# fp32 projections and score stacks filled by chunk in an attention and feed-forward block: second Q in step 0, one bank for both Vs

## The chip, the cores and the metric

One Trainium2 chip, all eight cores. Sixteen batches are shared out two to a core; no core speaks to another. The metric is the time on the device of the slowest core, in microseconds, as a median over runs.

## The reference

Per batch, x is 256 tokens of 256 columns and the context 256 rows of 192. All is fp32.

```python
x = x + xattn(layernorm(x), ctx, Wq, Wk, Wv, Wo, bo)   # 16 heads of 16
x = x + ffn(layernorm(x), w_gate, w_up, w_down)        # integer weights / 127, hidden 768
# xattn: softmax((x Wq)(ctx Wk)^T / 4) (ctx Wv) per head, then Wo and bo
# ffn:   (silu(x wg^T) * (x wu^T)) wd^T
```

## The kernel before

The program is written out by hand, engine by engine, and waits on semaphores. A core has two batches (b = 0, 1) of two token tiles (t = 0, 1). Where fp32 accuracy is wanted from fp16 matmuls, an operand is split: ScalarE rounds it to fp16 (the high half), and VectorE or GpSimd takes the rest (the low half).

**Preparation.** SP loads x, wk, wq, the second context, the second x, wv with wo, and the bias; ScalarE's queue loads the first context. `ctx_high`, `weight_high` and `weight_scaled` (ScalarE) and `context_weight_low`, `weight_low` (VectorE, GpSimd) split contexts and weights. VectorE takes the statistics (`stats_of`), GpSimd adds epsilon and takes the power -0.5 (`rstd_of`, L281 and L283), VectorE normalises (`normalise`, L394), TensorE transposes (`transpose_x`, L719), and `xt_high`, `xt_low` split the transpose. TensorE projects: `project_k` (L740) and `project_v` (L753) have ten matmuls of 256 columns a batch, `project_q` (L730) twelve. It starts with ten warm-up matmuls on the identity (L945). The order is: warm-ups, first x transposed, K and Q of batch 0, K of batch 1, second x transposed, both Vs. Q of batch 1 is done in steps 0 and 1.

**Stacks.** A score matmul works on one pair of heads. Its operands lie in `k_stack` and `q_stack`: in each half of the partitions 16 rows of blanks and three slots of 16 rows, with the high and low halves of K and Q, so that one product carries all cross terms. The slots are filled by transfers from SBUF to SBUF (`place`, L216), 64 KB each, six for each stack; SP issues most of them in order. Each waits for the whole of a batch's K or Q.

**Steps.** Sixteen steps s, one for each pair of heads of both batches (`scores`). In step s TensorE computes the scores of pair s (L774), VectorE their negative maxima (`reduce_max`, L445, two an s), TensorE turns the maxima of step s-1 and adds them to Q (L788, L791), ScalarE copies that (L617), TensorE computes the scores of pair s-2 again, transposed and with the maxima in them (L808), and ScalarE takes the exponent (L623). `weigh_values` (L846, fp32) multiplies a quad of four heads by V as soon as both pairs of it are there; V is padded to 32 columns with a column of ones, so that four heads lie side by side in the array. Quads 0 to 3 are those of batch 0, 4 to 7 those of batch 1; quads 4 to 7 stand behind the last steps.

**Way out.** `back` (L859) transposes the weighed values, `divide` divides by the sum, `transpose_o` transposes again, `project_o` (L890) multiplies by Wo with six matmuls of 256 columns a tile, `residual_and_stats` adds x and takes the second statistics, `normalise_second` (L401) and `transpose_second` (L877) lead to the feed forward. GpSimd meanwhile squares and sums the feed-forward weights (`sum_squares`, L309): if one is too large for fp16, another path is taken, by a flag that TensorE reads ahead of the feed forward. The rstd of batch 0 stands behind those squares in GpSimd's order. `feed_forward` has twelve `gate_up` (L923) and the `down` products (L937), with the end of batch 1's attention between them. SP stores the four tiles.

## Time and profile before

| | us |
|---|---|
| median of 3 runs (84.72 to 85.46) | 85.44 |
| the profiled execution | 85.01 |
| its span on the slowest core (core 2) | 83.2 |
| spans of all eight cores | 80.0 to 83.2 |
| TensorE busy in that span | 70.1 |
| VectorE busy | 56.2 |
| ScalarE busy | 46.5 |
| GpSimd busy | 42.6 |

The span runs from the first to the last instruction of a core; the execution is longer by what lies around it. PE is TensorE, DVE VectorE, ACT ScalarE, POOL GpSimd, SP the queue that issues most transfers; L12 is line 12 of the kernel. The granted clock of TensorE is 1.00 at 2.4 GHz and 0.50 at 1.2 GHz. Ends of matmuls are modelled, and those in a row overlap, so a row's time is less than its count by the mean of one.

### The profile page before, as it was taken

The numbers are of one execution on the slowest core, as the hardware profiler recorded it, in microseconds if no ns is written. First come the engines' busy times: TensorE is split into PE (matmuls) and PEld (weight loads), VectorE is DVE, ScalarE is ACT, GpSimd is POOL, SyncE is SP. The second block draws the span as 40 slices with busy tenths as digits, with TensorE's granted clock in tenths as the row PEclk, the third lists the DMA queues.
The fourth block names the chain that finished last, engine by engine and source line by source line (L and its number), as shares of the span: only waits on it lengthen the run. The fifth ranks groups of instructions, "written<-read, shape, count | busy, mean of one in ns | idle before, by whom it ended". The sixth has DMA issues, their size and how long they took to land.

```text
span 83.2 us, 1620 instructions; the slowest of 8 cores (80.0 to 83.2 us)
## 1 busy us (share of the span) xinstructions
PE 70.1 (84%) x597; PEld 42.3 (51%) x597; DVE 56.2 (68%) x119; ACT 46.5 (56%) x88; POOL 42.6 (51%) x52
## 2 busy tenths in 40 slices
PE   2990399944999997999999999998999999999800
PEld 2980246513344532344344543564788877888300
DVE  4857773199304889889889999096777773495620
ACT  4405552252026398988989989939363754464300
POOL 5964485099800899999999980004003856000000
PEclk9999855598555999999999999999999999999996
DMA  0998840259799996200000000000000000030022
GB/s 2 199 253 226 209 180 2 95 150 125 80 97 155 207 201 158 66 0 8 4 0 0 4 0 8 0 0 0 4 8 0 0 0 0 0 117 15 1 67 66
DMA packets 5145, 5.63 MB, mean 68 GB/s; under 512 B 624, under 2 KB 4464, under 8 KB 5136
## 3 DMA queue, kind: packets, MB, share of 16 engines
q1 hardware_dynamic: 3520, 3.87, 18.5%
q0 software_dynamic: 1392, 1.31, 12.0%
q10 hardware_dynamic: 224, 0.33, 1.7%
q8 instruction: 6, 0.10, 0.5%
q14 instruction: 3, 0.02, 0.1%
HBM read 4.59 MB, written 0.52 MB: 61 GB/s over the span
## 4 chain that ended last, share of the span: by engine, by line
PE 60%; DVE 17%; DMA 7%; POOL 4%; ACT 4%; issue 3%; DVEq 0%; POOLq 0%; ACTq 0%
PE banks L774 10%; PE banks L923 9%; PE banks L846 7%; DMA x<-in_x 7%; PE banks L753 6%; PE banks L730 6%; PE banks L937 5%; DVE xn L394 4%; PE banks L788 3%; PE banks L740 3%; POOL rstd L283 3%; PE banks L859 3%; DVE neg_max L445 2%; PE banks L791 2%; DVE xn L401 2%
## 5 line engine op out<-in xcount | busy, mean ns | idle before, releaser
L445 DVE TENSOR_REDUCE neg_max<-banks 128x2 f16<-128x512 f32 x32 | 20.9, 693 | 6.2 <-PE banks L774 6.1
L623 ACT ACTIVATE probs<-banks 128x1024 f32<-128x1024 f32 x16 | 16.4, 1025 | 0.0
L774 PE MATMUL banks<-k_stack,q_stack 64*128 64x256 f16 x64 | 12.5, 282 | 0.8 <-DVE neg_max L445 0.8
L808 PE MATMUL banks<-q_aug,k_stack 64*128 64x256 f16 x64 | 12.1, 274 | 0.2 <-ACT q_aug L617 0.2
L309 POOL TENSOR_TENSOR w_sq<-w_sq 128x1536 f32<-128x1536 f32 (+2 forms) x4 | 9.7, 2424 | 0.3
L923 PE MATMUL banks<-xt_h,w 128*128 128x256 f16 x48 | 9.2, 273 | 0.1
L923 PE MATMUL banks<-xt_l,w 128*128 128x256 f16 x48 | 9.2, 273 | 0.0
L846 PE MATMUL banks<-probs,v_pad 128*32 128x256 f32 x128 | 9.0, 386 | 0.0
L309 POOL TENSOR_TENSOR w_sq<-w 128x1536 f32<-128x1536 f16 x3 | 8.2, 2747 | 0.2
L617 ACT ACTIVATE q_aug<-banks 128x256 f16<-128x256 f32 x16 | 6.1, 384 | 3.0 <-PE banks L791 2.9
L649 ACT ACTIVATE probs<-banks 128x256 f32<-128x256 f32 x12 | 4.6, 380 | 5.8 <-PE banks L923 5.3
L365 POOL TENSOR_TENSOR probs<-probs 128x256 f16<-128x256 f32 x6 | 4.0, 679 | 7.2 <-ACT probs L653 7.2
L774 PEld LDWEIGHTS banks<-k_stack,q_stack 64*128 64x128 f16 x64 | 3.6, 95 | 7.2 <-DVE neg_max L445 4.1
L499 DVE SCALAR_TENSOR_TENSOR probs<-banks,probs 128x256 f32<-128x256 f32 x12 | 4.8, 416 | 3.2 <-ACT probs L649 3.1
L937 PE MATMUL banks<-w,probs 128*128 128x256 f16 x48 | 6.5, 273 | 0.1
L945 PE MATMUL banks<-ident 128*128 128x128 f32 x20 | 4.6, 429 | 1.7 <-POOL ones L275 1.7
L281 POOL TENSOR_TENSOR var_eps<-mean_var,eps 128x2 f32<-128x2 f32 x4 | 1.1, 266 | 9.5 <-DVE mean_var L383 9.5
L653 ACT ACTIVATE probs<-probs 128x256 f16<-128x256 f32 x12 | 4.8, 414 | 1.7 <-DVE probs L499 1.7
L719 PE MATMUL banks<-ident,xn 128*128 128x128 f32 x8 | 1.5, 308 | 5.2 <-DVE xn L394 5.2
L945 PEld LDWEIGHTS banks<-ident 128*128 128x128 f32 x20 | 4.3, 331 | 1.7 <-POOL ones L275 1.7
L937 PEld LDWEIGHTS banks<-w,probs 128*128 128x128 f16 x48 | 4.4, 98 | 1.3 <-DVE probs L504 0.6
L923 PEld LDWEIGHTS banks<-xt_h,w 128*128 128x128 f16 x48 | 4.5, 98 | 1.1 <-issue 0.3
(107 smaller groups left out, 142.6 us busy)
## 6 DMA issues: line engine op xcount, KB each, us to landing
x<-in_x SPq DMA_DIRECT2D x2, 256.0 KB, 7.0
wvo_raw<-in_wvo SPq DMA_DIRECT2D x1, 512.0 KB, 9.4
k_stack<-k_h SPq DMA_DIRECT2D x8, 64.0 KB, 2.9
out<-x SPq DMA_DIRECT2D x4, 128.0 KB, 3.1
w<-in_wg POOLq DMA_DIRECT2D x1, 384.0 KB, 7.5
w<-in_wu POOLq DMA_DIRECT2D x1, 384.0 KB, 9.7
w<-in_wd POOLq DMA_DIRECT2D x1, 384.0 KB, 11.8
q_stack<-q_h SPq DMA_DIRECT2D x5, 64.0 KB, 2.8
```

What stands on the lines that cost most here:

```text
L309: nc.gpsimd.tensor_tensor(dst, a, b, op).then_inc(squares_done, 1)
L445: nc.vector.tensor_reduce(neg_max[s % NEG_MAXES][:, :, HALF * e], bank(MAX_BANK[e]).rearrange("q (h k) -> q h k", h=NT), AXX, ALU.max, neg ...
L617: nc.scalar.activation(q_aug[s % AUGS][:], bank(MAXIMA_BANK)[:, 0:N], ACT.Copy).then_inc(max_copied, 1)
L623: nc.scalar.activation(probs[b][:, p].rearrange("k e j q -> k e (j q)"), banks[:, first:first + 2, :], ACT.Exp).then_inc(pair_exp, 1)
L730: last = nc.tensor.matmul(bank(QP_BANK[b])[:, N * c:N * (c + 1)], w[:, k, cols], v[:, k, :], start=(n + k == 0), stop=(n == 2 and k == DK ...
L753: last = nc.tensor.matmul(bank(VP_BANK[b])[:, D * t:D * (t + 1)], v[0:rows, k, P * t:P * (t + 1)], w[0:rows, k, :], start=(n == 0), stop=( ...
L774: last = nc.tensor.matmul(bank(MAX_BANK[e])[:, N * h:N * (h + 1)], q_stack[b][half(e), p, P * h:P * (h + 1)], k_stack[b][half(e), p, :], s ...
L808: last = nc.tensor.matmul(bank(SCORE_BANK[s % 2] + e)[:, N * k:N * (k + 1)], k_stack[b][half(e), p, P * k:P * (k + 1)], q_aug[s % AUGS][ha ...
L846: last = nc.tensor.matmul(bank(PV_BANK[n])[VW * h:VW * (h + 1), 0:N], v_pad[:, NT * b + k, 4 * g + h, :], probs[b][:, 2 * g + h // 2, h % ...
L923: last = nc.tensor.matmul(bank(psum)[:, N * n:N * (n + 1)], w[:, k, P * f:P * (f + 1)], v[:, k, :], start=(m + k == 0), stop=(m == len(ter ...
L937: last = nc.tensor.matmul(bank(Y_BANK[b][t])[:, D * t:D * (t + 1)], v[:, f, P * t:P * (t + 1)], w[:, f, :], start=(m + f == 0), stop=(m == ...
L945: nc.tensor.matmul(bank(VP_BANK[0])[:, 0:P], ident[:], ident[:], start=True, stop=True)
```

## The change

Contexts, weights and transposed x stay fp32 for the projections: the splitting of them goes, and with it the scale of 16. The context's 192 rows are two chunks of 96 instead of 128 and 64. Each projection of 128 output rows is two fp32 matmuls, each of which the compiler makes two instructions. K and Q of batch 0 are rounded and stacked by chunk, a chunk being four pairs of heads: the first three transfers of each stack serve steps 0 to 3, the next three steps 4 to 7. A transfer goes to every fourth partition, in rows of 512 bytes for batch 0 and of 1 KB for batch 1, and the whole stacks are blanked first. The second V goes into step 1 and shares bank 6 with the first. Batch 0's output projection moves into steps 14 and 15, its residual and second split are done in one piece, and batch 1's last two quads and its back transposes move behind. The addition of epsilon goes from GpSimd to VectorE. The loads of the feed-forward weights wait for the first stacks. A token's partition changes (two neighbouring tokens share one), so x is loaded in rows of 2 KB.

The diff, cut to its core:

```diff
-WARM_UPS = 10
+WARM_UPS = 17
...
         def weigh_step(n, k):
 
+            if n == QUADS - 1:
+                return 2 * n + LAG + 2
             return 2 * n + LAG + 2 + k if n < QUADS else STEPS + n - QUADS
 
-        END = weigh_step(NB * QUADS - 1, NT - 1) + 1
+        END = STEPS + LAG
         TAIL = weigh_step(QUADS - 1, NT - 1) + 1
         OUT_STEP = TAIL + NT
+        PROJECT_STEP = OUT_STEP + 1
...
+        def place(queue, rows, part, r, done, chunks=slice(0, DK)):
+
+            queue.dma_start(rows[r::SLOTS, QP * chunks.start:QP * chunks.stop, :], part[:, chunks, :]).then_inc(done, 16)
...
+            stack_keys(0, slice(0, 1), 1, k_half)
+            stack_queries(0, slice(0, 1), 1, q_half)
+            stack_keys(0, slice(1, DK), DK, k_stacked[0])
+            stack_queries(0, slice(1, DK), DK, q_stacked[0])
+            stack_keys(1, slice(0, DK), DK + 1, k_stacked[1])
+            stack_queries(1, slice(0, DK), DK + 1, q_stacked[1])
...
+            rstd_of(0)
+            rstd_of(1)
             for padded in neg_max:
                 nc.gpsimd.memset(padded[:], 0.0).then_inc(pads_ready, 1)
+            pool.wait_ge(q_stacked[0], 16 * 3)
             load_weights([w[:] for w in w16], w16_loaded, 16)
-            weight_low("o")
...
+                dve.wait_ge(mv_done, n + 1)
+                nc.vector.tensor_scalar(var_eps[n][:], mean_var[n][:, :, 1], EPS, None, ALU.add).then_inc(var_done, 1)
...
             stats_of(0, 0)
-            dve.wait_ge(ctx_hi[0], 1)
-            nc.vector.tensor_tensor(ctx_l[0][:], ctx_raw[0][:], ctx_h[0][:], ALU.subtract).then_inc(ctx_lo[0], 1)
             normalise(0, 0)
-            context_weight_low("k")
-            xt_low(0, XT_BANK[0])
+            k_low(0, 0)
+            k_low(0, 1)
             dve.wait_ge(x_loaded[1], 16)
             stats_of(1, 1)
-            k_low(0)
-            q_low(0)
+            q_low(0, 0)
+            q_low(0, 1)
             normalise(1, 1)
-            context_weight_low("v")
-            k_low(1)
-            xt_low(1, XT_BANK[1])
+            second_k_low()
...
+            k_high(0, 0)
+            copy_xt(0)
+            k_high(0, 1)
+            q_high(0, 0)
+            q_high(0, 1)
+            second_k_high()
             act.wait_ge(pads_ready, 2)
             v_copy(0)
-            v_copy(1)
-            weight_high("o", w_loaded["vo"])
-            weight_scaled("o")
...
+            copy_xt(1)
...
+            exp_pair(STEPS - 1)
+            copy_pv(QUADS + 1)
+            act.wait_ge(xt2_ready, NT)
+            nc.scalar.activation(xt_h[0][:].rearrange("p k t -> p (k t)"), bank(FIRST_OUT_BANK),
+                                 ACT.Copy).then_inc(xt2_hi, NT)
+            copy_pv(QUADS + 2)
+            nc.scalar.activation(table_out[:], eps[:], ACT.Silu)
+            copy_pv(QUADS + 3)
+            gate_silu(0, 0)
...
+                for k in range(DK):
+                    last = nc.tensor.matmul(projected(QP_BANK[b], c), w_f["q"][:, k, P * c:P * (c + 1)], xt[b][:, k, :],
+                                            start=(k == 0), stop=(k == DK - 1))
...
+            project_k(0, 0)
             transpose_x(0, XT_BANK[0])
-            project_k(0)
+            project_k(0, 1)
             for c in range(DK):
                 project_q(0, c)
-            project_k(1)
+            for c in range(DK):
+                project_k(1, c)
+            project_v(0)
             transpose_x(1, XT_BANK[1])
-            for b in range(NB):
-                project_v(b)
 
             def feed_forward(split):
                 gate_up(0, 0, split)
                 for t in range(NT):
-                    transpose_o(1, t)
+                    back(1, t)
                 gate_up(0, 1, split)
...
                 scores(s)
-                if s < DK:
-                    project_q(1, s)
+                if s == 0:
+                    for c in range(DK):
+                        project_q(1, c)
+                if s == 1:
+                    project_v(1)
```

The order of TensorE's instructions in the preparation, before: the last two matmuls of the second K, the second x's transposes, and the first five of twenty matmuls of V (names are output, then the two operands; _h and _l are high and low halves, the number is the batch).

```order
L740 MATMUL banks<-ctx_h1,wk_h 128x256
L740 MATMUL banks<-ctx_l1,wk_h 128x256
L719 MATMUL banks<-ident,xn1 128x128 x4
L753 MATMUL banks<-wv_h,ctx_h0 128x256
L753 MATMUL banks<-wv_l,ctx_h0 128x256
L753 MATMUL banks<-wv_h,ctx_l0 128x256
L753 MATMUL banks<-wv_h,ctx_h0 128x256
L753 MATMUL banks<-wv_h,ctx_l0 128x256
```

The same engine now, from the first instruction on; _f marks an fp32 tile.

```order
L906 MATMUL banks<-ident 128x128 x17
L713 MATMUL banks<-ctx_f0,wk_f 128x256 x2
L691 MATMUL banks<-ident,xn0 128x128 x4
L713 MATMUL banks<-ctx_f0,wk_f 128x256 x2
L702 MATMUL banks<-xt0,wq_f 128x256 x4
L713 MATMUL banks<-ctx_f1,wk_f 128x256 x4
L725 MATMUL banks<-wv_f,ctx_f0 128x256 x4
L691 MATMUL banks<-ident,xn1 128x128 x4
L744 MATMUL banks<-k_stack0,q_stack0 128x256 x4
L702 MATMUL banks<-xt1,wq_f 128x256 x4
```

The first V stands ahead of the second x's transposes, a chunk of K ahead of the first's, and the first scores (L744) come right behind, with the second Q after them.

SP's queue, before, from the first stack transfer on (k_h0 is the high half of K of batch 0).

```order
L216 DMA k_stack0<-k_h0 16x4x512 [waits k_hi]
L216 DMA k_stack0<-k_h0 16x4x512 x3
L216 DMA k_stack0<-k_l0 16x4x512 [waits k_lo]
L216 DMA k_stack0<-k_l0 16x4x512
L216 DMA q_stack0<-q_h0 16x4x512 [waits q_hi]
L216 DMA q_stack0<-q_l0 16x4x512 [waits q_lo]
L216 DMA q_stack0<-q_l0 16x4x512
```

SP's queue now, from the same place on.

```order
L210 DMA k_stack0<-k_h0 32x4x256 [waits k_hi,queries_blank,keys_blank]
L210 DMA k_stack0<-k_h0 32x4x256
L210 DMA k_stack0<-k_l0 32x4x256 [waits k_lo]
L210 DMA q_stack0<-q_h0 32x4x256 [waits q_hi]
L210 DMA q_stack0<-q_h0 32x4x256
L210 DMA q_stack0<-q_l0 32x4x256 [waits q_lo]
L210 DMA k_stack0<-k_h0 32x4x256 [waits k_hi]
```

Six transfers stand ahead of the first score now instead of twelve (three of which went by other queues); the seventh row is the second chunk.

TensorE ahead of the feed forward, before: the last of the output projection of batch 0, the weighing of quads 5 to 7, the flag, the second transposes of batch 0, the back transposes of batch 1, the read of the flag.

```order
L890 MATMUL banks<-wo_h,ot_l0 128x256 x2
L846 MATMUL banks<-probs1,v_pad 32x256 x24
L898 MATMUL banks<-too_large,ones 1x1
L877 MATMUL banks<-ident,xn0 128x128 x4
L859 MATMUL banks<-ident,o_t1 128x128 x8
L1002 TENSOR_LOAD w_large
```

The same place now, from the weighing of quad 4 on.

```order
L816 MATMUL banks<-probs1,v_pad 32x256 x8
L778 MATMUL banks<-q_aug0,k_stack1 128x256 x4
L816 MATMUL banks<-probs1,v_pad 32x256 x8
L862 MATMUL banks<-too_large,ones16 1x1
L816 MATMUL banks<-probs1,v_pad 32x256 x8
L846 MATMUL banks<-ident,xn0 128x128 x4
L816 MATMUL banks<-probs1,v_pad 32x256 x8
L969 TENSOR_LOAD w_large
```

The output projection is gone from here, quad 6 stands between the flag and the second transposes, quad 7 behind them, and the back transposes are in the feed forward.

## Rows read from the trace of the kernel before

**Rows 1.** The chain that ended last, in order of time: start, length (us), what.

```profile
0.75 5.44 DMA x<-in_x
...
9.50 0.80 PE banks L719 x4
...
20.43 5.22 PE banks L753 x20
...
54.12 0.44 DVE x L481
...
57.25 0.42 DVE xn L401
...
59.45 1.04 PE banks L923 x8
```

**Rows 2.** Busy time by stretch, core 2: stretch, length, PE, PEld, DVE, ACT, POOL, clock, DMA.

```profile
6.30:9.50 3.20, 0.00 (x0) 0.00 (x1) 2.28 (x8) 1.96 (x4) 1.19 (x2) 1.00 0.97 246
9.90:16.70 6.80, 6.72 (x30) 3.46 (x28) 2.97 (x8) 2.31 (x4) 3.46 (x5) 0.50 0.25 89
...
20.10:25.30 5.20, 4.98 (x23) 2.10 (x23) 1.47 (x3) 1.19 (x2) 2.39 (x4) 0.50 0.95 97
27.00:50.00 23.00, 22.21 (x241) 9.42 (x239) 21.33 (x39) 19.37 (x30) 21.79 (x12) 1.00 0.31 59
59.40:78.80 19.40, 18.99 (x164) 15.70 (x164) 13.21 (x37) 9.63 (x28) 4.85 (x8) 1.00 0.05 16
```

**Rows 3.** Timeline of TensorE, core 2: start, length (us), instruction.

```profile
1.66 4.64 PE L945 MATMUL banks<-ident 128*128 128x128 f32 x20 [1.66 <-POOL ones L275]
...
54.67 2.80 PE L846 MATMUL banks<-probs,v_pad 128*32 128x256 f32 x48
```

**Rows 4.** Line 945 on core 6: duration (ns) min/median/max, first and last start.

```profile
L945 PEld LDWEIGHTS banks<-ident x20: 192/333/338, 1.7 to 5.1; 128*128 128x128 f32 x20
L945 PE MATMUL banks<-ident x20: 274/421/579, 1.7 to 5.2; 128*128 128x128 f32 x20
```

**Rows 5.** Groups of instructions by line: count, then busy us, mean ns, idle before.

```profile
L374 DVE SCALAR_TENSOR_TENSOR k_l<-banks,k_h 128x512 f16<-128x512 f32 x2 | 1.4, 691 | 1.1 <-ACT k_h L598 1.1
...
L629 ACT ACTIVATE o_t<-banks 128x256 f32<-128x256 f32 x4 | 1.4, 378 | 1.4 <-PE banks L846 1.4
...
L594 ACT ACTIVATE xt_h<-banks 128x512 f16<-128x512 f32 x2 | 1.2, 597 | 2.6 <-PE banks L719 2.6
...
L374 DVE SCALAR_TENSOR_TENSOR wk_l<-wk_raw,wk_h 128x256 f16<-128x256 f32 x1 | 0.4, 418 | 0.0
```

**Rows 6.** Timeline of SP: two issues of stack transfers in a row.

```profile
18.18 1.23 SPq L216 DMA_DIRECT2D q_stack<-q_l  x2
```

**Rows 7.** Transfers by line: count, KB each, median us from issue to landing.

```profile
k_stack<-k_h SPq DMA_DIRECT2D x8, 64.0 KB, 2.9
...
w<-in_wg POOLq DMA_DIRECT2D x1, 384.0 KB, 7.5
...
k_stack<-k_l SPq DMA_DIRECT2D x4, 64.0 KB, 5.7
```

**Rows 8.** Timeline of VectorE in the steps: first, fourth and last two steps' reductions.

```profile
26.19 1.29 DVE L445 TENSOR_REDUCE neg_max<-banks 128x2 f16<-128x512 f32 x2 [4.59 <-PE banks L774]
...
31.22 2.69 DVE L445 TENSOR_REDUCE neg_max<-banks 128x2 f16<-128x512 f32 x4
...
48.65 2.68 DVE L445 TENSOR_REDUCE neg_max<-banks 128x2 f16<-128x512 f32 x4
```

**Rows 9.** Timeline of GpSimd: first weight load, first and last of the squares.

```profile
20.21 0.72 POOL L301 DMA_DIRECT2D w<-in_wg  x1
...
31.30 5.57 POOL L309 TENSOR_TENSOR w_sq<-w 128x1536 f32<-128x1536 f16 x2
...
43.30 6.41 POOL L309 TENSOR_TENSOR w_sq<-w_sq 128x1536 f32<-128x1536 f32 x3
```

**Rows 10.** Timeline of ScalarE in the tail.

```profile
56.21 1.28 ACT L683 ACT_TABLE_LOAD   x1
```

498 lines of the change are left out of this document (218 added, 280 removed).

## The prediction

> **What bounds the kernel now.** I read the chain that ended last first, as a list in order of time [rows 1]. The reader is to see three stretches in it. From 0 to 25.3 us the core prepares: x lands at 6.2, its first half is transposed at 9.50, and the stretch ends with twenty matmuls of V in one piece, 5.22 us from 20.43, right ahead of the first score. From there to about 51 the sixteen steps of the scores run. From 54.12 (residual of the first batch) over 57.25 (its second normalisation) to 59.45 (first gate and up) lies a serial tail, and from 59.45 the feed forward.
>
> Then the busy time by stretch [rows 2]. Between 6.3 and 9.5 TensorE does nothing, and from 9.9 to 16.7 and from 20.1 to 25.3 it has the lower of its two levels, 1.2 GHz (0.50 in the row), while it is busy nearly without a gap: half of the preparation is paid at double price. In the steps (27 to 50) it has 2.4 GHz and is busy 22.2 of 23.0 us, VectorE 21.3. The feed forward is TensorE's own: 18.99 busy of 19.40. So time is to be had ahead of 25.3 and between 51 and 59.45, and the rest moves as a block.
>
> **Part 1, the start.** What goes: all splitting of context, wk, wq, wv and xt into two halves on ScalarE, VectorE and GpSimd, and the 52 fp16 matmuls of 256 columns ahead of the first score (10 + 12 + 10 + 20). What comes: 16 fp32 products of 256 columns (K 4, Q 4, second K 4, first V 4). Each is two instructions. Price at 2.4 GHz: 48 fp32 instructions of 256 columns, four of them side by side, take 2.80 us [rows 3], so 12 rounds of 0.233 us, 0.47 us a product. At 1.2 GHz: 20 warm-up instructions of 128 columns take 4.64 us [rows 3], 0.232 each, so 0.93 a product of 256 columns. These are the two ends; I take 0.47, because the warm-ups (now 17, 34 instructions, between 6 and 7.9 us, ending near 8.3) and the first K reach to where the transposes begin, so the 3.2 us of idleness after which the level fell [rows 2] is gone. On core 6 the warm-ups already sped up at their end, from 421 to 274 ns an instruction [rows 4].
>
> The Trainium skill (TensorE: Matmul & The Clock Gate, section "Weight-path perf modes — Fast Weight Load (FWL) and DoubleRow") says that the fast way of loading weights is off for fp32, which speaks against this change. On core 6 fp32 loads take 333 ns in the median [rows 4] while instructions on core 2 follow each other in 232 [rows 3], so here they lie beside the matmul before. By the rule alone each load would stand bare; that is a rival below.
>
> The times, one after the other. x is normalised near 9.2, since the variance's addition goes to VectorE (transposes at 9.50 before [rows 1]). Transposes to 9.8. ScalarE copies xt once, 0.60 [rows 5], to 10.45, while TensorE does the second chunk of K (two products, 0.93) to 10.75. Q's two chunks: 11.7 and 12.6. Second K to 14.5, first V to 16.35, second x transposed to 17.0: TensorE can score at 17.0. The other condition is the stack's first half. Q's first chunk is rounded by 12.1 (0.38 [rows 5]). Its low part stands on VectorE behind the first low K's and the second x's statistics, so 12.85 plus 0.42 [rows 5] gives 13.3. On SP it is the third of three issues of about 0.61 (two took 1.23 [rows 6]), starting at 13.4, and a stack transfer lands 2.9 us after its issue [rows 7]: 16.3. So TensorE is later by 0.7, and the first reduction starts at 17.5 instead of 26.19 [rows 8], a gain of 8.7. With packets half as long and twice as many the landing may be later; 5.7, the other row of the same size [rows 7], is the far end, and 2.9 the nearer, since at 13 us the big loads are over.
>
> **Part 2, steps 0 to 3.** Second Q (4 products, 1.9 us) stands in step 0 behind ScalarE's second copy of xt (17.65), second V (1.9) in step 1. Before, twelve fp16 matmuls of Q stood there and V did not. I get: Q to 19.55, step 1 and V to 22.2, third reduction from 22.45, fourth from 23.8, where it was 31.22 [rows 8]. The gain is now 7.4; 1.3 is given back.
>
> **Part 3, steps 4 to 15.** Same work per step. The first output projection now stands in steps 14 and 15 as fp32 (0.93 each, the first ahead of the last reductions), the weighing of the last quad moves one step forward, and one step less holds it. I charge 0.6. The last reduction ended at 51.33 (48.65 + 2.68 [rows 8]); now 51.33 - 7.4 + 0.6 = 44.5.
>
> **Part 4, the tail.** Before, 2.8 us passed between that and the residual at 54.12, since the low half of the output and its projection stood between; now the projection is done when the reduction ends. From residual to normalisation took 3.13 (54.12 to 57.25 [rows 1]); in one piece and with one GpSimd instruction less, 2.9. That gives 47.4. Here a second condition is near: GpSimd must have ended its squares of the weights. Before, their loads went out at 20.21 and the squares ran from 31.30 to 49.71 [rows 9], behind the addition of the bias. Now the loads wait for the first stacks, which land near 20.0, so they go out at the same time; the first square can start when the first weight lands (7.5 us [rows 7], 27.7), the second with the next weight. I get an end 3.45 earlier, 46.3, against variances ready at 46.5. So the two are level, and I take 47.5 for the normalisation: 9.75 earlier.
>
> From normalisation to gate and up took 2.2 (57.25 to 59.45 [rows 1]). Now TensorE first weighs the seventh quad, behind the flag (a third of the 2.80 us [rows 3], 0.9), and rounding and low half are one wide piece each (0.60 and 0.69 [rows 5]) instead of two overlapped narrow ones: 3.0. Gate and up start at 50.5, 8.95 earlier.
>
> **Part 5, the feed forward.** It now holds the second batch's eight back transposes (0.9) and fp32 output projections (1.9 for 1.3). Their wait is new: they need the last quad's copy, which ScalarE makes only behind the table load (1.28 [rows 10]). In that time TensorE has one gate and up, 0.9 us, to do, so about 0.7 us idle, and everything of the second batch comes later against it, another 0.4 at its second transposes. As TensorE has no slack there [rows 2], all counts: 0.9 + 0.6 + 0.7 + 0.4 = 2.6. Queued behind that wait are the other gate and ups, and for them ScalarE, VectorE and the down projections.
>
> **Sum.** 8.95 - 2.6 = 6.35 us. The profiled execution took 85.01 us, its span 83.2; the median of the three runs is 85.44, so it is a typical one. 85.01 - 6.35 = 78.66: 78.6 us.
>
> **Rivals.** First, the slower one: TensorE stays at 1.2 GHz through the projections. Place: the stretch from the warm-ups' end to the second V. Price: 24 products by 0.46, 11.0 us, so 78.6 + 11.0 = 89.6. It decides from 14 products on (14 by 0.46 is the whole gain). For it speaks that on core 2 two thirds of the old preparation ran at that level [rows 2]; against it that the idleness ahead of each fall is filled now. 4 in 100 slower, 3 in 100 somewhere level.
>
> Second, bare weight loads: an fp32 product whose load does not lie beside the matmul before it. The shortest load is 0.192 us [rows 4]; 48 instructions by that are 9.2, so 87.8. The pitch of 0.232 with loads of 0.333 speaks against it: 2 in 100.
>
> Third, the stack's first half lands late, 5.7 after the issue in place of 2.9: 2.8 less the 0.7 of slack, 2.1 more, 80.7. For it: more and shorter packets, and a queue that carries wv, wo and the bias ahead of them. 15 in 100.
>
> Fourth, GpSimd is the last in the tail: each microsecond by which the weights land later is one at the normalisation. With all three 2 us later it is 1.8 more, 80.4; with both this and the third, 82.5. The weights now share the transfers with the whole second stack. 15 in 100.
>
> Fifth, the feed forward hides what I charge it, 2.6 less: 76.0. 8 in 100.
>
> The forecast itself, 77.2 to 80.0: 53 in 100. A measurement of this kernel tells about 1% (0.85 us) from no change. The forecast, the third, fourth and fifth are all faster by more: 91 in 100; within 1%: a part of the first, 3; slower: the rest of it and the second, 6. The range from 76.2 to 82.6 leaves out the first two, a part of the fifth, and little at the upper end.
>
> **What would show it.** Granted clock of TensorE 1.00 from 8 to 25 us in the changed profile; if a stretch there reads 0.50, part 1 is wrong. First reduction at 17.5, released by TensorE: if a transfer releases the first score instead, the third rival holds. Fourth reduction at 23.8; last one's end at 44.5. Normalisation near 47.5, with GpSimd's last square ending within 1 us of the variances. A gap of TensorE behind the first gate and up of 0.7 us that ends with ScalarE's copy of the last quad; from gate and up to the last matmul 21.9 us instead of 19.3. It is wrong as a whole if the first reduction starts behind 22 us, or if the time is outside the range.

## The result, and the profile after

The changed kernel takes 81.8 us (median of 10 runs, 81.33 to 83.87), the kernel before 85.37 us beside it. The ratio is 0.9606, with a 95% interval from 0.956 to 0.9651: 3.9% faster. The forecast was 78.6 us, so the time lies inside the range of 76.2 to 82.6, but outside the likeliest case (77.2 to 80.0): about half of the gain is missing. Medians, here and below, are over all runs; ratios leave out those in a slower state that some executions of every kernel fall into. The profiled execution took 81.95 us, 80.1 of them in the span of core 4, the slowest; the spans of the other seven go from 77.6 to 79.0.

The page of core 4 first: its slices of the span, with TensorE's granted clock and the share of the DMA engines.

```profile
PE   1999999979996996699999998978999799999700
...
PEclk9999999999999999999999999999999999999997
DMA  0979722334279999200000000000000000030021
```

The clock row, which was at the lower level in two long stretches of the preparation [rows 2], is at the upper one up to the last slice. The DMA row is the one to keep in mind: from the 13th to the 16th slice (24 to 32 us) the DMA engines are full, in the middle of the steps.

The chain that ended last on core 4, in order of time: start, length (us), what.

```profile
1.66 6.83 PE banks L906 x34
8.48 0.86 PE banks L713 x4
...
12.47 1.73 PE banks L713 x8
14.20 1.74 PE banks L725 x8
...
21.32 2.09 SPq L210
23.45 9.13 DMA q_stack<-q_l
...
44.26 1.06 PE banks L854 x4
...
46.30 1.06 PE banks L854 x4
...
49.28 0.39 ACT q_aug L589
...
50.11 1.88 PE banks L816 x30
51.99 0.60 PE banks L846 x4
```

Against [rows 1] the reader is to see three things. The preparation is short and all TensorE's. Then the chain leaves the engines: from 21.32 to 32.68 it runs through the last of the second x's stack transfers, with 2.09 us for an issue on SP and 9.13 for the transfer, where the kernel before had 2.9 to 5.7 for its pieces of half the size [rows 7]. And in the tail it goes from the two output projections (L854) over ScalarE's last copy of the maxima (49.28) to TensorE's weighing of quads 5 and 6 (L816, 1.88 us), with the second transposes (L846) behind them.

VectorE on core 4, against [rows 8]: the first reductions, the two around step 8, the last, and the second normalisation.

```profile
16.80 1.30 DVE L420 TENSOR_REDUCE neg_max<-banks 128x2 f16<-128x512 f32 x2 [1.25 <-PE banks L744]
...
22.41 2.75 DVE L420 TENSOR_REDUCE neg_max<-banks 128x2 f16<-128x512 f32 x4 [0.96 <-PE banks L744]
...
30.28 1.30 DVE L420 TENSOR_REDUCE neg_max<-banks 128x2 f16<-128x512 f32 x2 [0.25 <-PE banks L744]
...
33.16 1.30 DVE L420 TENSOR_REDUCE neg_max<-banks 128x2 f16<-128x512 f32 x2 [1.26 <-PE banks L744]
...
45.75 1.30 DVE L420 TENSOR_REDUCE neg_max<-banks 128x2 f16<-128x512 f32 x2 [0.76 <-PE banks L744]
...
50.31 0.73 DVE L380 TENSOR_SCALAR xn<-x,mean_var,rstd 128x256 f32<-128x256 f32 x2 [0.24 <-POOL rstd L273]
```

From step 4 to step 7 (30.28) the steps follow each other by 1.55 us; step 8, the first of the second x, starts 2.88 us behind it. VectorE's row names TensorE as the one it waited for. TensorE's own row says what TensorE waited for, and a second one shows the gap in the feed forward:

```profile
32.68 0.27 PE L744 MATMUL banks<-k_stack,q_stack 64*128 64x256 f16 x1 [1.28 <-DMA q_stack<-q_l]
...
54.12 0.39 PE L884 MATMUL banks<-xt_h,w 128*128 128x256 f16 x2 [0.54 <-DVE xt_l L451]
...
55.38 1.09 PE L829 MATMUL banks<-ident,o_t 128*128 128x128 f32 x8 [0.22 <-ACT o_t L601]
```

So TensorE waits 1.28 us for a transfer ahead of step 8; gate and up start at 54.12. On core 2 of the same execution nothing waits there, and the same rows show what the steps cost by themselves:

```profile
33.99 1.30 DVE L420 TENSOR_REDUCE neg_max<-banks 128x2 f16<-128x512 f32 x2
35.61 0.42 DVE L427 COPY o_t<-banks 128x256 f32<-128x256 f32 x1 [0.32 <-PE banks L816]
36.38 1.29 DVE L420 TENSOR_REDUCE neg_max<-banks 128x2 f16<-128x512 f32 x2 [0.35 <-PE banks L761]
...
40.03 2.68 DVE L420 TENSOR_REDUCE neg_max<-banks 128x2 f16<-128x512 f32 x4
43.47 1.29 DVE L420 TENSOR_REDUCE neg_max<-banks 128x2 f16<-128x512 f32 x2 [0.76 <-PE banks L744]
```

Step 10 with both halves of quad 3 takes 2.39 us to the next, not 1.55, and the last reduction waits 0.76 for TensorE, which has the first output projection ahead of it.

GpSimd on core 4, against [rows 9]: the weight loads, the end of the squares, the second normalisation's root.

```profile
19.38 0.91 POOL L286 DMA_DIRECT2D w<-in_wg  x1 [4.92 <-DMA q_stack<-q_l]
...
39.65 6.39 POOL L294 TENSOR_TENSOR w_sq<-w_sq 128x1536 f32<-128x1536 f32 x3
49.56 0.71 POOL L273 TENSOR_TENSOR rstd<-var_eps,power 128x2 f32<-128x2 f32 x1 [3.52 <-DVE var_eps L363]
```

The squares end at 46.04, close to the 46.3 of the forecast (on the other seven cores at 42.2 to 46.0), and GpSimd then waits 3.52 us for the variances. The transfers that overlap there, from issue to landing:

```profile
w<-in_wg POOLq DMA_DIRECT2D x1, 384.0 KB, 7.7
...
w<-in_wd POOLq DMA_DIRECT2D x1, 384.0 KB, 12.8
...
q_stack<-q_l SPq DMA_DIRECT2D x2, 64.0 KB, 1.9
...
q_stack<-q_l SPq DMA_DIRECT2D x1, 128.0 KB, 9.1
```

The two first-stack transfers of the same kind, before the weights, land in 1.9 us; the one beside the weights takes 9.1.

### The profile page after: what moved, and what is told of

Its sections match the earlier page's. It is cut to its first block, busy times and chain, and to the rows that moved or that the text cites. A ratio compares the mean times of both kernels' runs of the same rounds, so it can differ in the third digit from the quotient of the medians.

```text
span 80.1 us, 1570 instructions; the slowest of 8 cores (77.6 to 80.1 us)
## 1 busy us (share of the span) xinstructions
PE 69.4 (87%) x587; PEld 46.5 (58%) x587; DVE 49.7 (62%) x111; ACT 41.4 (52%) x81; POOL 34.7 (43%) x41
## 4 chain that ended last, share of the span: by engine, by line
PE 63%; DMA 11%; ACT 7%; DVE 5%; SPq 3%; issue 3%; POOL 2%; DVEq 0%; POOLq 0%; ACTq 0%
DMA q_stack<-q_l 11%; PE banks L884 9%; PE banks L906 9%; PE banks L744 7%; PE banks L898 5%; PE banks L816 5%; PE banks L854 5%; PE banks L702 5%; PE banks L713 4%; SPq L210 3%; PE banks L829 3%; PE banks L758 3%; PE banks L725 2%; PE banks L761 2%; DVE xn L380 2%
## 5 line engine op out<-in xcount | busy, mean ns | idle before, releaser
L420 DVE TENSOR_REDUCE neg_max<-banks 128x2 f16<-128x512 f32 x32 | 20.9, 693 | 7.4 <-PE banks L744 6.9
L744 PE MATMUL banks<-k_stack,q_stack 64*128 64x256 f16 x64 | 12.0, 274 | 2.2 <-DMA q_stack<-q_l 1.3
L816 PE MATMUL banks<-probs,v_pad 128*32 128x256 f32 x128 | 9.0, 387 | 0.0
L744 PEld LDWEIGHTS banks<-k_stack,q_stack 64*128 64x128 f16 x64 | 3.5, 94 | 9.0 <-DVE neg_max L420 3.9
L273 POOL TENSOR_TENSOR rstd<-var_eps,power 128x2 f32<-128x2 f32 x4 | 2.8, 701 | 13.3 <-DVE var_eps L363 13.3
L906 PE MATMUL banks<-ident 128*128 128x128 f32 x34 | 6.8, 393 | 1.7 <-POOL ones L267 1.7
L906 PEld LDWEIGHTS banks<-ident 128*128 128x128 f32 x34 | 6.6, 304 | 1.7 <-POOL ones L267 1.7
L884 PEld LDWEIGHTS banks<-xt_l,w 128*128 128x128 f16 x48 | 4.7, 98 | 0.5
```

Source lines behind the costliest of these rows:

```text
L420: nc.vector.tensor_reduce(neg_max[s % NEG_MAXES][:, :, HALF * e], bank(MAX_BANK[e]).rearrange("q (h k) -> q h k", h=NT), AXX, ALU.max, neg ...
L744: last = nc.tensor.matmul(bank(MAX_BANK[e])[:, N * h:N * (h + 1)], q_stack[b][half(e), column(b, p), P * h:P * (h + 1)], k_stack[b][half(e ...
L816: last = nc.tensor.matmul(bank(PV_BANK[n])[VW * h:VW * (h + 1), 0:N], v_pad[:, NT * b + k, 4 * g + h, :], probs[b][:, 2 * g + h // 2, h % ...
L884: last = nc.tensor.matmul(bank(psum)[:, N * n:N * (n + 1)], w[:, k, P * f:P * (f + 1)], v[:, k, :], start=(m + k == 0), stop=(m == len(ter ...
L906: nc.tensor.matmul(bank(BRIDGE_BANK)[:, 0:P], ident[:], ident[:], start=True, stop=True)
```

## The experiments

The theory after reading the two profiles: of the 3.3 us missing on the slowest core, 1.3 are the late query stack of the second x, which shares the DMA engines with the weights; most of the rest is work that the change put into TensorE's chain (steps 10 to 15, and the weighing ahead of the second transposes). Rivals: the stall only hits a core that is late anyway; the squares have room, so the weights may move freely; the projections in the steps are hidden beside VectorE. All experiments start from the changed kernel, ratios are to the kernel before, measured beside them.

**The weights earlier, behind the first half of the first stack.**

```diff
-            pool.wait_ge(q_stacked[0], 16 * 3)
+            pool.wait_ge(q_half, 16 * 3)
             load_weights([w[:] for w in w16], w16_loaded, 16)
```

> The three weight loads are issued when the first halves of the first x's stacks have landed (about 16.3 us) instead of when all of them have (about 19.4). Theory (the second x's query stack comes late because it shares the DMA engines with the weights; that stall in front of step 8 is 1.3 us on the slowest core of the changed kernel, 0.7 on another, none on the other six): the weights are through about 3 us sooner, the last transfer of the second query stack lands 5 to 7 us after its issue instead of 9.1, step 8 does not wait on any core, and the slowest core loses 1.0 to 1.3 us: about 80.8 instead of 81.8. GpSimd's squares end 3 us sooner too (about 43), which alone brings nothing, since the variances come after them already. Rival (the stall only happens on a core that is late anyway for another reason, its start): 81.8, with the spans spread as before. A loss is possible if the second halves of the first x's stacks, now beside the weights, land after 24 us: then step 4 waits and the time is 82 to 84.

Measured: 83.36 us, ratio 0.9763 (0.9723 to 0.9803), slower than the changed kernel. Step 8 waited on no core, as the theory had it, but the possible loss came true: the first stack's second half, now beside the weights, was late. TensorE's row for step 4 on core 4:

```profile
26.14 0.27 PE L744 MATMUL banks<-k_stack,q_stack 64*128 64x256 f16 x1 [1.92 <-DMA q_stack<-q_l]
```

The stall did not go, it moved to another stack, and there it was longer: four cores wait, three of them 1.85 to 2.07 us. On these three the granted clock reads 0.50 from 28 to 30 us, behind the wait, and their spans are 81.2 to 81.6; on the fourth, which waits 1.21 us, the clock stays at 1.00 and the span is 78.6. So a part of this loss is the clock.

**The weights behind the whole second stack.**

```diff
-            pool.wait_ge(q_stacked[0], 16 * 3)
+            pool.wait_ge(q_stacked[1], 16 * 3)
```

> The three weight loads are issued only when the second x's query stack has landed. Theory: that stack then lands about 2 us after its issue (near 25.5 us), step 8 waits nowhere, but the weights arrive about 5.5 us later than now (first one near 33) and GpSimd's 18.2 us of squares and additions end near 51.5 instead of 46 to 47.5; the root of the second normalisation stands behind them on GpSimd, so normalisation starts near 52.3 instead of 50.3 on the slowest core and 48.3 on the others: 84 to 85.5 us. It shows the price of the other end of the trade: how far the squares may slip before they decide. Rival (the squares have slack of several us): 80.5 to 81.8.

Measured: 84.71 us, ratio 0.995 (0.9906 to 0.9993), within the 84 to 85.5 of the theory. On core 0 the query stack's last transfer landed 2.0 us after its issue. On core 4, where the first and third reductions start at 16.81 and 22.41 as they did in the changed kernel, step 8 starts at 31.82 instead of 33.16: the stall, by itself, is 1.34 us. But the squares end late; GpSimd on core 0, and the granted clock behind it (stretch, length, PE, PEld, DVE, ACT, POOL, clock, DMA share, GB/s):

```profile
43.63 6.41 POOL L294 TENSOR_TENSOR w_sq<-w_sq 128x1536 f32<-128x1536 f32 x3
50.12 0.71 POOL L273 TENSOR_TENSOR rstd<-var_eps,power 128x2 f32<-128x2 f32 x1
```

```profile
48.00:50.00 2.00, 1.13 (x20) 0.42 (x16) 1.00 (x1) 1.40 (x2) 1.92 (x2) 1.00 0.00 0
50.00:52.00 2.00, 1.13 (x13) 0.73 (x17) 1.50 (x5) 0.00 (x0) 0.75 (x2) 0.63 0.00 0
52.00:54.00 2.00, 2.00 (x20) 0.86 (x15) 0.00 (x0) 0.00 (x0) 0.00 (x0) 0.52 0.00 0
```

The root now stands right behind the squares, without idleness: they decide. While TensorE waits it is busy 1.13 us of two, and then it is granted the lower level, near 0.52, for the transposes and the weighing: on core 0 gate and up start 4.6 us behind the normalisation instead of 3.8. So the price was more than the squares' delay.

**Second transposes ahead of the weighing of quad 6.**

```diff
             count_flags()
-            for k in range(NT):
-                weigh_values(NB * QUADS - 2, k)
             for t in range(NT):
                 transpose_second(0, t)
-            for k in range(NT):
-                weigh_values(NB * QUADS - 1, k)
+            for n in (NB * QUADS - 2, NB * QUADS - 1):
+                for k in range(NT):
+                    weigh_values(n, k)
```

> The transposes of the second normalisation stand ahead of the weighing of quad 6 on TensorE instead of behind it. Theory (between the normalisation and the first gate and up, 3.8 us measured against 3.0 in the forecast, the transposes wait 0.9 us for the weighing of quad 6, which is issued in front of them): transposes at 51.1 instead of 52.0, gate and up 0.8 earlier, but the copy of the last quad still follows the table load, which moves by only 0.5: 81.2 to 81.4 us. Rival (the copy of quad 6, now later, delays the table load by as much as the transposes gain): 81.8.

Measured: 81.93 us, ratio 0.9589 (0.9537 to 0.9641): by itself not to be told from the changed kernel. In the trace it does what the theory says: on every core gate and up start 3.2 us behind the normalisation instead of 3.8. On core 1 the gap ahead of the back transposes grows from 0.22 to 0.45 us, as they wait for the copy behind the table load; so, as an estimate, about 0.4 of the 0.6 is left, too little to see beside the stall of step 8, which hit cores 0, 2, 5 and 7 of this run.

**10 warm-ups, as before.**

```diff
-WARM_UPS = 17
+WARM_UPS = 10
```

> 10 warm-up transposes of the identity instead of 17, as in the kernel before. Theory A (the warm-ups only fill the wait; x is normalised at 7.0 us and its transposes come at 9.2 because warm-ups and the first key chunk are in front of them): everything up to the last reduction comes 1.2 us earlier, 80.6 us. Theory B (the seven more warm-ups are what brings the clock to 2.4 GHz for the projections; the kernel before, with 10, was granted 0.90 to 0.97 on average): the granted clock falls to half somewhere between 7 and 20 us, the projections take up to twice their 7.2 us, and the time is 84 to 89.

Measured: 83.4 us, ratio 0.9741 (0.9683 to 0.9799). Slower than the changed kernel by 1.6 us, as theory B has it in direction, though not by the 2 to 7 of its numbers. TensorE on core 1:

```profile
1.66 4.63 PE L906 MATMUL banks<-ident 128*128 128x128 f32 x20 [1.66 <-POOL ones L267]
7.37 2.05 PE L713 MATMUL banks<-ctx_f,wk_f 96*128 96x256 f32 x4 [1.08 <-DMA wk_f<-in_wk]
...
11.77 3.00 PE L702 MATMUL banks<-xt,wq_f 128*128 128x256 f32 x8
```

and on core 0 of the same execution:

```profile
7.20 1.10 PE L713 MATMUL banks<-ctx_f,wk_f 96*128 96x256 f32 x4 [0.91 <-DMA wk_f<-in_wk]
...
9.45 1.98 PE L702 MATMUL banks<-xt,wq_f 128*128 128x256 f32 x8
```

On core 1 the same four instructions take 2.05 instead of 1.10 us and Q 3.00 instead of 1.98: half rate into Q. The granted clock of core 1 does not show it:

```profile
PEclk9999999999999999999999999999999999999999
```

Its first reduction starts at 19.10, that of core 0 at 15.75. Three cores of eight were hit (1, 2 and 7); why these, when core 0 waits about as long behind as many warm-ups, stays open. And there was little to win: on these two cores the key weights land at 7.2 and 7.4, so fewer warm-ups only make TensorE wait 0.9 to 1.1 us for them. So the longer warm-up is what part 1 of the prediction took it for, a cover of the stretch in which TensorE would wait: without it some cores lose the rate, and with it no core of the profiled runs does.

**14 warm-ups.** The same line with 14.

> 14 warm-up transposes instead of 17. Theory (the spread of the first reduction, 15.7 to 16.9 us, is how long a core's warm-ups take: at first 0.23 us for each of their two parts, later 0.12, and the later that changes the later they end; on the slowest core they end at 8.5, 1.3 after the key weights have landed): the warm-ups of a late core end near 7.6, its first reduction comes 0.6 to 0.9 sooner, the others stay, as they now wait for the key weights at 7.2: 0.3 to 0.8 us under the changed kernel on the same chip. Rival (as with 10, on some cores the warm-ups end before the rate has risen, and the projections run at half of it): a core with a first reduction after 17.3, and 0.5 us or more above it.

Measured: 83.09 us, ratio 0.9629 (0.9547 to 0.9711), not to be told from the changed kernel. In the profiled run the first reductions start between 15.7 and 16.7 us, where two executions of the changed kernel had 15.7 to 16.8, and no core falls back; but the two slowest cores, 3 and 5, are the two on which step 8 waits longest (1.10 and 1.02 us), and their first reductions, at 16.37 and 16.16, are not the latest.

**The doubled weighing undone.**

```diff
-            if n == QUADS - 1:
-                return 2 * n + LAG + 2
             return 2 * n + LAG + 2 + k if n < QUADS else STEPS + n - QUADS
```

> Quad 3 of the first x is weighed in two steps (10 and 11) as in the kernel before, not both halves in step 10; the back transposes, the division and the output projection of the first x follow one step later. Theory (the doubled weighing costs the 0.85 us by which step 11 starts late, but it buys the place for the projection, so nothing is lost by it on balance): step 10 to step 11 takes 1.55 us instead of 2.40, and the last reduction ends 1.5 to 2 us sooner, but the output projection now stands behind it, the first residual starts where it does now within 0.3 us, and the time is 81.5 to 82.1. Rival (the doubled weighing is a loss of 0.85 us on the path): 80.9 to 81.1.

Measured: 82.25 us, ratio 0.9551 (0.9472 to 0.9631), no change that shows. On core 0 steps 10 and 11 are 1.55 us long again and the last reduction ends at 43.74 instead of 44.98. But the projections follow behind it: the first residual starts at 46.19, 0.8 later than in the changed kernel (45.39), more than expected, and gate and up start at 52.16 against 52.06. The 0.85 us of step 10 are not lost on balance: the projections take their place.

**Second Q ahead of step 0**, ScalarE's rounding with it, VectorE's in step 0 instead of step 1.

```diff
             transpose_x(1, XT_BANK[1])
+            for c in range(DK):
+                project_q(1, c)
...
             for s in range(END):
                 scores(s)
-                if s == 0:
-                    for c in range(DK):
-                        project_q(1, c)
```

> The second x's query projection stands ahead of step 0 instead of in it (with its copies next to it on ScalarE and VectorE). Theory (the projection costs TensorE 1.9 us wherever it stands, and waits 0.5 for the copy of the transposes; in step 0 about half of it lies beside the first reduction, but the second query stack is issued only when the weights' transfers are under way): the first reduction starts at 19.2 to 19.6 us instead of 15.9 to 16.8, the third 1.5 to 1.8 later than now, the second query stack lands about 2 us sooner and step 8 does not wait; a core without the stall now gets 1.6 longer, the slowest 0.3 to 0.5: 82.2 to 82.8. Rival (the stall on the slowest core is worth more than the early start): 81.0 to 81.6.

Measured: 82.5 us, ratio 0.963 (0.9577 to 0.9684). The sum is the theory's, one of its reasons is not. Step 8 waits on no core, but the stack does not land 2 us sooner: its last transfer is issued at 20.3 to 21.6 us (20.9 to 23.5 in the changed kernel) and lands 7.8 to 9.9 us after that. It is needed later (on core 0 the third reduction comes at 23.25 instead of 21.70), and that is enough. Every core has its first reduction at 18.4 to 19.7, and the spans lie closely together, 79.1 to 80.5. The start that the change bought by moving Q is given back, and the stall goes with it: level with the changed kernel by the ratio.

**One weight ahead of the second stack, two behind it.**

```diff
-            load_weights([w[:] for w in w16], w16_loaded, 16)
+            load_weights([w[:] for w in w16], w16_loaded, 16, range(1))
             pool.wait_ge(bo_loaded, 16)
             add_bo(0)
             add_bo(1)
+            pool.wait_ge(q_stacked[1], 16 * 3)
+            load_weights([w[:] for w in w16], w16_loaded, 16, range(1, 3))
```

> Only the gate weights are loaded where all three were; the up and down weights are issued when the second x's query stack has landed, and GpSimd adds the bias to x in between. Theory (the query stack is late because of the 1.2 MB of weights beside it): with 0.4 MB beside it, it lands 3 to 5 us after its issue instead of 9.1, no core waits in front of step 8, the last reduction of the slowest core ends at 45.7 instead of 47.05; the up weights land near 31.7 and the down weights near 33, so the squares end near 47.1, level with the variances (47.2 on a core without the stall): 80.3 to 81.0. Rival (the up and down weights, issued 6 us later, arrive too late, and the squares decide, as they did with all three behind the stack): 82 to 83.5.

**Two ahead, one behind.** The same edit with the bound 2 in both ranges.

> The gate and up weights are loaded where all three were, and only the down weights when the second x's query stack has landed. Theory: with 0.8 MB beside it the query stack lands 5 to 7 us after its issue, near 29 to 30, in time for step 8 at 31.8 on every core; the down weights land near 34, when GpSimd is through with the first two at about 35: the squares end where they do now, 80.3 to 80.8. Rival (half the weights beside the stack delay it as much as all of them, since its transfers are small pieces that wait in turn): it still lands near 32, 81.6 to 81.9.

Measured: 82.51 us, ratio 0.9596 (0.9512 to 0.968), and 84.27 us, ratio 0.9827 (0.9756 to 0.9899). The first is not to be told from the changed kernel, the second is slower than it. With one weight beside it the query stack's last transfer lands 3.9 to 5.6 us after its issue on the eight cores (median 4.9), with two 6.2 to 8.6 (7.2), with all three 7.0 to 10.3 (medians of 7.9 to 9.5, over the profiles in which they stand where the changed kernel has them). The ranges overlap, but the medians rise with the bytes beside it, and the rival of the run with two ahead (half the weights delay it as much as all) is not borne out. Step 8 waits on no core with one, for 0.3 us on one core with two. But GpSimd works in order: in both it stands still until the stack has landed before its first square. One row of each, core 0 with one ahead and core 1 with two, shows the wait in front of the rest of the loads:

```profile
27.66 0.74 POOL L286 DMA_DIRECT2D w<-in_wu  x1 [4.75 <-DMA q_stack<-q_l]
```

```profile
30.50 0.86 POOL L286 DMA_DIRECT2D w<-in_wd  x1 [6.91 <-DMA q_stack<-q_l]
```

The squares then end at 49.95 and 49.78 on these cores, and the normalisation waits for them. This wait comes from where the experiment put the loads in GpSimd's order, and the theory's sum had not put the squares behind it. With two ahead the slowest cores, 4 and 6, lose more: their squares end at 50.86 and 50.48, TensorE waits, and the granted clock then reads 0.50 from 52 to 54 us.

**Gate weights at the start; then gate and up at the start** (the same edit with the bound 2 in both ranges).

```diff
             rstd_of(0)
+            pool.wait_ge(x_loaded[1], 16)
+            load_weights([w[:] for w in w16], w16_loaded, 16, range(1))
             rstd_of(1)
...
-            load_weights([w[:] for w in w16], w16_loaded, 16)
+            load_weights([w[:] for w in w16], w16_loaded, 16, range(1, 3))
```

> The gate weights are loaded as soon as the second x has landed (about 7.5 us), before any stack is written; up and down weights stay where all three were. Theory (what is late is only the second x's query stack, because of the bytes beside it, and where weights are loaded decides both that and the squares): with 0.8 MB beside it instead of 1.2 the query stack lands 6 to 8 us after its issue, no core waits more than 0.3 us in front of step 8, the squares end no later than now, and the time is 1.0 us under that of the changed kernel on the same chip. Rival (the gate weights now delay the first stack's first half, as the earlier loads delayed its second half): the first reduction starts 0.5 to 1.5 later than 15.7 to 16.9 us, and nothing is won.

> Gate and up weights are loaded as soon as the second x has landed, the down weights where all three were. Theory: only 0.4 MB beside the second query stack, which lands 3 to 5.6 us after its issue (3.9 to 5.6 with one weight beside it, measured); no core waits in front of step 8; the squares end near 42 to 43: 1.3 us under the changed kernel on the same chip, and the cores agree within 1.3 us (what is left of the spread is the start). Rival (0.8 MB at the start delay the first stack): the first reduction starts 1 to 2 us later and the time is that of the changed kernel or above it.

Measured: 81.71 us, ratio 0.956 (0.9492 to 0.9627), no change that shows; and 87.41 us, ratio 1.0219 (1.0123 to 1.0315), slower than the kernel before. With one weight both sides were right in part: step 8 waits on one core, 0.5 us, but the first reduction is at 16.0 to 18.0. Two weights still stand beside the query stack there, and it lands 6.0 to 9.3 us after its issue (median 7.1), as in the run with two ahead. With two at the start the first score waits for the first stack. TensorE on core 3:

```profile
20.99 0.61 PE L746 MATMUL banks<-k_stack,q_stack 64*128 64x256 f16 x4 [5.17 <-DMA q_stack<-q_l]
21.53 3.78 PE L704 MATMUL banks<-xt,wq_f 128*128 128x256 f32 x8
```

and the stretch behind it:

```profile
22.00:24.00 2.00, 2.00 (x6) 1.55 (x6) 0.98 (x2) 0.00 (x0) 1.64 (x3) 0.50 0.28 58
```

TensorE stood idle for 5.17 us, and then its clock is at the lower level: second Q takes 3.78 us instead of 1.99. This is what the third rival of the prediction named, the first stack's half late, brought about here by the weights, and it costs both the wait and the clock.

**The changed kernel again, beside these.**

> The changed kernel itself, beside the others on the same chip: 81.3 to 82.4 us; on one to four of the eight cores step 8 waits 0.4 to 1.8 us for the last transfer of the second query stack, which lands 7.5 to 9.5 us after its issue on every core; the slowest core is one of those that wait.

Measured: 81.88 us, ratio 0.9605 (0.9551 to 0.9658). Step 8 waits on six of the eight cores (more than expected), by 0.35 to 1.3 us, and the slowest, core 6, is the one with the longest wait; the transfer lands 7.4 to 9.8 us after its issue. The two that do not wait are here those that start first (first reduction at 16.14 and 16.20, the others at 16.36 to 16.82), so a late start and the stall go together in this execution. But a late start is neither needed nor enough: in the run with half the projection core 4, which starts at 15.96, waits longest (1.36 us), and in the run with the doubled weighing undone core 1, which starts at 16.71, does not wait. So the rival that only a core late for another reason is hit does not hold.

**The weights one by one.** Gate when the first stack's first halves have landed, up where all three were, down behind GpSimd's first square.

```diff
-            pool.wait_ge(q_stacked[0], 16 * 3)
-            load_weights([w[:] for w in w16], w16_loaded, 16)
+            for n, wait in enumerate((q_half, q_stacked[0])):
+                pool.wait_ge(wait, 16 * 3)
+                load_weights([w[:] for w in w16], w16_loaded, 16, (n,))
...
                     into(w_sq[:, n, :], flat, flat, ALU.mult)
+                    if n == 0:
+                        pool.wait_ge(q_stacked[1], 16 * 3)
+                        load_weights([w[:] for w in w16], w16_loaded, 16, (2,))
```

> The weights are loaded one by one: gate when the first halves of the first x's stacks have landed (16.3 us), up where all three were (19.4), down after GpSimd's first square and the landing of the second query stack (about 28). Theory (the late query stack, 1.0 to 1.3 us on the slowest core, is lost to the bytes beside it; every other place tried for the weights took that back elsewhere, the first stack's second half, its first half, or the squares): step 4 does not wait, since only 0.4 MB stand beside the second halves; the query stack lands 4 to 6 us after its issue and step 8 waits nowhere; down weights land near 33, the squares end at 45 to 46.5, before the variances: 1.0 to 1.3 us under the changed kernel, 80.6 to 80.9, ratio to the kernel before 0.943 to 0.950. Rival (there is no place for 1.2 MB between the stacks without a loss): one of step 4, step 8 or the second normalisation waits, 81.5 or more.

Measured: 80.86 us, ratio 0.9491 (0.9442 to 0.954), as the theory had it. Core 1, the slowest: step 8 comes 1.55 us behind step 7, the query stack lands in 2.6 us (2.1 to 3.0 over the cores, sooner than the theory's 4 to 6), and GpSimd waits 2.28 for the variances.

```profile
30.33 1.29 DVE L424 TENSOR_REDUCE neg_max<-banks 128x2 f16<-128x512 f32 x2 [0.25 <-PE banks L748]
...
31.88 1.29 DVE L424 TENSOR_REDUCE neg_max<-banks 128x2 f16<-128x512 f32 x2
```

```profile
q_stack<-q_l SPq DMA_DIRECT2D x1, 128.0 KB, 2.6
```

```profile
48.26 0.71 POOL L273 TENSOR_TENSOR rstd<-var_eps,power 128x2 f32<-128x2 f32 x1 [2.28 <-DVE var_eps L367]
```

No other wait takes the stall's place, and 1.0 us comes back. The landing is nearly that without weights, and two more rows of core 1 show what stood beside it:

```profile
22.05 0.58 SPq L210 DMA_DIRECT2D q_stack<-q_l  x1
...
22.97 0.72 POOL L286 DMA_DIRECT2D w<-in_wu  x1 [6.54 <-DMA q_stack<-q_l]
```

With the gate weights beside it the first stack's second half lands later, so the up weights, which wait for it, are issued at 22.97 and no longer near 19.4: 0.9 us behind the query stack's last issue, when the gate weights (issued at 15.53, landed 6.7 us later) are almost through. On the eight cores the up weights follow 0.1 to 1.3 us behind that issue; on core 3 of the next run they go out 0.2 us ahead of it, and there the stack takes 4.8 us. So what the edit bought is, above all, an order in time: the stack ahead of the weights.

**The same, with the second transposes first.** Both edits together.

> The same with the transposes of the second normalisation ahead of the weighing of quad 6. Theory: with the stall gone, the 0.6 us by which gate and up start sooner shows as 0.2 to 0.4 at the end, since the copy of the last quad stands behind the table load: 0.2 to 0.4 under the run before, 80.3 to 80.6. Rival: nothing more than the run before it.

Measured: 80.17 us, ratio 0.9411 (0.9349 to 0.9473), the fastest of all; the spans lie between 77.1 and 78.1. The difference of the two medians, 0.7, is above the expected 0.2 to 0.4, but the two intervals overlap. It takes less time than both the kernel before and the changed kernel.

**Half of the first output projection.**

```diff
-                for k in range(DK):
+                for k in range(DK if b == 1 else 1):
                     last = nc.tensor.matmul(way_out(b, t), ot[b][:, k, P * t:P * (t + 1)], w_f["o"][:, k, :],
-                                            start=(k == 0), stop=(k == DK - 1))
+                                            start=(k == 0), stop=(k == DK - 1 or b == 0))
```

> Only the first of the two chunks of the first x's output projection is multiplied (the second half of the heads is left out of the first x's attention output); all else as in the changed kernel. Theory (from step 8 to the second normalisation TensorE is the chain, so what the change put into steps 14 and 15, two projections of 1.06 us, counts in full): each takes 0.53, the wait of the last reduction falls from 0.76 to 0.25 us, the first residual starts 1.06 sooner and the time is 0.8 to 1.1 under the changed kernel. Rival (VectorE and ScalarE bound those steps, as the before's 1.83 us a step with a division do, and the projection is hidden): 0 to 0.3 under it.

Measured: 80.79 us, ratio 0.9455 (0.9364 to 0.9546), 1.0 to 1.1 us under the changed kernel's two medians: the theory's 0.8 to 1.1. In the trace a halved projection takes 0.63 us from its start to the next scores, not 0.53, so 0.43 each were taken out. On core 1 the last reduction waits 0.32 instead of 0.76, and the first residual starts 28.44 us behind the first reduction, against 29.30 on core 0 of the changed kernel: 0.86 sooner, all that was taken out. So TensorE is the chain in the last steps, and the rival (hidden beside VectorE) falls. The rest of the difference of the medians is within their spread.

## Why the prediction was half right

Point by point, on the slowest core:

- Part 1, the start, held in its main steps: first reduction at 16.80, forecast 17.5, released by TensorE. The fp32 products cost 0.43 us each (eight instructions in 1.73, the chain above), forecast 0.47; the clock row shows the upper level throughout, and the run with 10 warm-ups shows what it would be without the cover. The stack's first half landed after 1.9 us, not 2.9. The rivals of the lower clock, the bare weight loads and the late first half all fall here. One step was right by luck: x is normalised at 7.0 us, not near 9.2, and the transposes still start at 9.19, about where they were put, because TensorE has the warm-ups (to 8.48) and the first chunk of K ahead of them.
- Part 2 held at its end: third reduction at 22.41, forecast 22.45; the fourth near 23.9, forecast 23.8. Two misses cancel there: second Q ends at 19.1, half a microsecond sooner than the 19.55 of the sum, and from there to the third reduction it takes 3.3 us, not 2.9.
- Part 3 is the step that failed: "Same work per step", a charge of 0.6, for which no sum from rows is given. From the fourth reduction (23.86, the end of the row of four at 25.16 less one pair of 1.30) to the end of the last (47.05) it took 23.2 us, 3.1 more than before (20.1, from 31.22 to 51.33 [rows 8]). On core 2, which has no stall, it is 21.8, 1.7 more. So the charge was too small by 1.1 for the work itself, and 1.3 to 1.4 us are a wait that the prediction did not have. The run with the weights behind the stack shows the wait by itself (1.34), the runs with one, two and three weights beside the stack show its landing later with more of them, and the run with the weights one by one gets 1.0 us back. Of the work, the rows of core 2 show where it lies: 0.84 us in step 10 (2.39 instead of 1.55), where both halves of quad 3 are weighed, and 0.76 ahead of the last reduction, where the first projection stands, 1.6 of the 1.7. The run with half the projection shows that TensorE pays the projections in full; the undone doubling shows that its 0.85 us in step 10 only stand for work that would come later.
- The mistake behind the wait: the fourth rival says "The weights now share the transfers with the whole second stack" and prices it on the wrong side. It asked what the stack does to the weights (GpSimd's squares: they ended at 46.04, forecast 46.3) and not what the weights do to the stack. Without the stall step 8 starts at 31.82 (core 4 of the run with the weights behind the stack); the prediction gives no landing for the transfer that it needs.
- Part 4, the tail: from the last reduction to the normalisation 3.26 us, forecast 3.0. The level race with GpSimd did not take place, since the variances came 2.9 us later than forecast; the runs with all weights behind the stack, and with one or two ahead, show that it was near: GpSimd's wait for the variances, 3.52 us on core 4 and 1.27 on core 2, is the room that there is on these cores. From normalisation to gate and up 3.8 us, forecast 3.0. The step that was mis-sized is the weighing "behind the flag": it is not quad 6 alone, quad 5 is late too, because ScalarE makes the last copy of the maxima (49.28) only behind an exponential, and both quads stand ahead of the transposes. Putting the transposes first gave back 0.6 of the 0.8.
- Part 5 held in sum: from gate and up (54.12) to the last matmul (75.7) 21.6 us, forecast 21.9, against 19.3. The gap ahead of the back transposes, forecast 0.7, is 0.22, ended by ScalarE's copy as forecast. The fifth rival falls.
- That 81.8 lies in the range at all is luck: the room above the forecast stood for the third and the fourth rival, up to 82.5 with both, and neither of them took place.

The sum on the slowest core: part 3 adds 2.5 (47.05 against 44.5), the way to the normalisation 0.3, that to gate and up 0.8, the feed forward takes 0.3 off: 3.3 us, the difference of the profiled 81.95 and the forecast of 78.66.

The Trainium skill (DMA: Bandwidth & Descriptors, section "Issuing engines are not separate DMA queues") says that transfers started from different engines run on the same 16 DMA engines and are mixed with each other there. The trace agrees: SP's 128 KB landed in 2.0 us with no weights beside them and in 9.1 with GpSimd's three loads.

What stays open: why, with the same loads, the landing differs by up to 2.9 us between cores of one execution (7.4 to 10.3 with the doubled weighing undone), and so on how many of them step 8 waits. And how much of the gain at the start is the higher clock and how much the work taken out was not taken apart by a run; on core 1 of the run with 10 warm-ups, at half rate into Q, the first reduction still starts at 19.10 instead of 26.19.

## What to carry to other kernels

When a change moves a transfer, write down for each transfer that is under way with it when it is needed, and price the sharing in both directions: what is late on either side. Here a load that is large and not urgent was better issued piece by piece, each piece where nothing urgent stands beside it, than moved as a block: of seven other places for these weights only the one that spread all three was a gain that shows. And look in the trace at when a load that waits for something is really issued: a place in the program's order is not a time. With eight cores the time is that of the unluckiest, so a transfer that lands just in time on most of them is a wait.

## What the runs showed of the hardware that was not expected

- The landing of a 128 KB stack transfer from one part of SBUF to another went from 2.0 us with nothing beside it to 3.9 to 5.6 with 0.4 MB of weights, 6.0 to 9.3 with 0.8 MB and 7.0 to 10.3 with 1.2 MB; on core 4 of the changed kernel its neighbour's issue on SP also took 2.09 us, where two earlier issues took 1.24 together.
- The lower clock followed a wait for a transfer, though not each: after 5.17 us of waiting TensorE was granted 0.50 (the row from 22 to 24 us above), and second Q took 3.78 us; after 1.92 us, with the weights earlier, it was granted 0.50 from 28 to 30 us; after 1.28 us in the changed kernel the granted clock stayed at 1.00.
- At the very start the granted clock reads 1.00 while the instructions run at half rate (core 1 with 10 warm-ups: 2.05 us for what takes 1.10 on core 0). There the durations have to be read, not the clock column.
